# Clears of two widths on GpSimd, block 0's deviations behind all results, and a reordered second-layer head, in a two-layer mixture-of-experts kernel

## The chip, the cores and the metric

The kernel runs on one core of a Trainium2 chip. The metric is device time in microseconds (us) of one execution. The reference's output must be met; one launch computes everything, from the inputs in HBM to the output in HBM.

## What is computed

`x` has 32 sequences of 128 rows of 128 numbers, 4096 tokens. Two layers follow, each a residual step:

```python
x = x + moe0(cond0(x), ...)      # 8 experts, top 2: gelu(x @ W1[e] + b1[e]) @ W2[e] + b2[e], gates normed
h = rnn(x)                       # h_t = tanh(x_t @ Wx + b + h_(t-1) @ Wh), 128 steps in time
x = x + moe1(h)                  # shared SwiGLU expert + top 2 of 8 SwiGLU experts;
                                 # the router sees a layer norm of h
```

Each token goes to its two experts only. So both layers sort tokens by expert: rows are scattered into a region of HBM per expert, read back as slots of 128 rows of one expert, multiplied, and each slot's results are scattered to their tokens' places in HBM.

## The kernel before

The tokens are 8 blocks of 512 (16 time steps of 32 sequences). Five instruction streams, one per engine, are written out by hand in `build`; semaphores tie them together. Each engine works its stream in order.

In the first layer, GpSimd (POOL) sends the rows of the dispatch by indirect DMA (`scatter0`, 64 sends, line 516), then the results of 71 slots (`send_result`, line 550). Ahead of each of these sends stands `rest`: a memset of the unused tile `pause`, 128 columns wide (line 506), and a wait for it. SyncE (SP) loads the slots' rows. PE, ACT and DVE work them in `slots0`; DVE's `gate_result` (lines 1051 to 1054) writes `y_row`, which has 24 places, and POOL sends it off.

The results of one block are read back as `parts` when enough of them have landed: the first 47 results for blocks 0 to 4 (`results_landed(0, DONE[0])`), all 71 for blocks 5 to 7. DVE adds them to `base` (`add_one`, line 1080, `sum_x1`, line 1085), and PE turns a block for the recurrence.

The stream is the recurrence: 8 blocks `i` of 16 steps, in `stream_body` of each engine. A step is a matmul on PE (`rnn_step`) and a tanh on ACT (line 655), which ends in `h_done`. Between the steps stands the work of the block before: shared expert (`pair`, `multiply`, `down1`), router, and dispatch. For the router DVE makes a variance (`variance1`, line 839), POOL turns it into one over the standard deviation (`inv_std`, line 542, tile `rstd`), and DVE goes on with `logits1` (line 847). In DVE's stream the second half of the shared expert's product, `multiply(i - 1, 1)` (line 1094), stands behind that, and ACT's router tanh stands at step 12 among the recurrence's own.

POOL's stream there: `inv_std(0)` stands in the first layer's results, ahead of result 69 of 0 to 70 (`FIRST_STD_AT`). Then come, block by block, `inv_std(i - 1)` and the dispatch sends of earlier blocks (`scatter1`), whose times are given by `scatter_step(m)`: send m waits until the recurrence has done that step. Blocks 0 to 5 (48 sends) go in the stream without a rest. Each send but a block's first two waits until the send of the same pick a tile earlier has landed (`send`). Behind the 48 stand `inv_std(7)`, the 8 sends of block 6, and the results; the 8 sends of block 7 stand ahead of results 8 to 15, one each.

The second layer's slots (`slots1`) are 4 shared slots and 71 expert slots. Its first table of slots (`tables[2]`, made from the counts of blocks 0 to 5 by `sum_table`, lines 1006 to 1010, and `write_table`, lines 1017 to 1028) tells SP which rows to load. SP waits for the table, then for the sends of blocks 0 to 5, and loads rows (line 409). The first 55 results let it read `parts` of blocks 0 to 5, which DVE adds behind slots 61, 64 and 67 (`add_parts`, lines 1204 and 1205); all 71 results let it read blocks 6 and 7, the last work of the kernel.

Of the kernel before, what the change touches and what calls it, by code (L numbers as in the profile page):

```python
# [36 lines left out]
P = 128  # L37
B, T, D = 32, 128, 128
E, HID, TOPK = 8, 256, 2
NC = HID // P  # L40
STEPS = 16
BLK = STEPS * B
TOK = T * B
NB = TOK // BLK
NT = BLK // P
# [14 lines left out]
SPLIT = 6  # L60
# [41 lines left out]
GAP_FILL = 20  # L102


VAR_STEP = 5
ONE_AT = {0: (1,), 1: (4,)}, {0: (2, 3), 2: (5,), 3: (6,), 4: (7,)}


def scatter_step(m):

    return min(2 * STEPS + 3 + 2 * m, STEPS * NB)


POST_AT = {"logits": 3, "one": 4, "two": 5, "gates": 8, "rows": 9, "ranks": 11, "blocks": 14, "slots": 16}
# [17 lines left out]


FIRST_X1_AT, FIRST_TURN_AT = 66, ALL_SLOTS + 3
FIRST_STD_AT = 69
HELD_ROWS = ALL_SLOTS // ROWS_RING * ROWS_RING + -(-BLK // ROW)


# [1 line left out]
FIRST_OUT = 2  # L140


PAUSE = 128


def b_use(n):
# [66 lines left out]
def build(nc, consts, x, fside_BxS_0, cond_1024, L0_cond_coeffs, L0_ffn_Wg, L0_ffn_bg, L0_ffn_W1, L0_ffn_b1,  # L213
# [5 lines left out]
    with ExitStack() as ctx:  # L219
        def sb(name, shape, dt=F32):  # L220
            return ctx.enter_context(nc.sbuf_tensor(name, shape, dt))
# [78 lines left out]
        rt.update({k: sb("rt_" + k, [P, GT, E + 1]) for k in ("d", "th", "num", "den", "e")})  # L300
        rs = {k: sb("rs_" + k, [P, GT]) for k in ("m1", "s1", "s2", "sum", "top", "den", "inv")}
        picks = rt["pick0"], rt["pick1"]
        unused, pause = sb("unused", [P, 1]), sb("pause", [P, PAUSE])
        stats, moments = sb("stats", [P, NT, 6]), sb("moments", [P, NT, 2])
        var, rstd = sb("var", [P, NT]), sb("rstd", [P, NT])
        hrows = [hrow0, hrow1]
# [180 lines left out]
        @block.gpsimd  # L487
        def _(pool):
            pool.memset(prow[:, :], 0.0).then_inc(cleared, 1)

            def factor(n, c):

                pool.wait_ge(poly_ready, 3 * n - c)
                src = scond[:, c, n * STEPS:(n + 1) * STEPS].rearrange("p (q r) -> p r q", q=4)
                pool.tensor_tensor(
                    sfac[:, c, :].rearrange("p (r q b) -> p r q b", r=4, q=4),
                    src.unsqueeze(3).to_broadcast([96, 4, 4, B]),
                    delta[:, :].unsqueeze(1).unsqueeze(1).to_broadcast([96, 4, 4, B]),
                    ALU.mult).then_inc(sfac_ready, 1)

            rests = [0]

            def rest():

                rests[0] += 1
                pool.memset(pause[:, :], 0.0).then_inc(rested, 1)  # L506
                pool.wait_ge(rested, rests[0])

            def send(layer, n, t, k):

                ring = 2 + layer
                q = n % ring
                sent = tiles_on(layer, q, n) + t
                if layer and t:
                    pool.wait_ge(scattered[layer][q][k], 16 * sent)
                pool.indirect_dma_start(regions[layer], bass.IndirectOffsetOnAxis(ap=poss[layer][q][:, t, k:k + 1], axis=0),  # L516
                                        hrows[layer][:, q, t, k, :], None).then_inc(scattered[layer][q][k], 16)

            def scatter0(g):

                pool.wait_ge(z_copied, GROUPS[g][-1] + 1)
                pool.wait_ge(pos_ready[0], g + 1)
                pool.sem_inc(scatter_go, 1)
                for t in range(tiles_of(0, g)):
                    for k in range(TOPK):
                        rest()
                        send(0, g, t, k)

            def scatter1(m):

                n, i = divmod(m, NT * TOPK)
                if i == 0:
                    pool.wait_ge(b_free, b_use(n) + 1)
                    pool.wait_ge(pos_ready[1], n + 1)
                    pool.sem_inc(scatter_go, 1)
                if n < SPLIT:
                    pool.wait_ge(h_done, scatter_step(m) + 1)
                send(1, n, *divmod(i, TOPK))

            def inv_std(n):  # L540
                pool.wait_ge(var_ready, n + 1)
                pool.tensor_tensor(rstd[:, :], var[:, :], const["power"], ALU.pow).then_inc(rstd_ready, 1)

            def send_result(layer, r):

                s, mark = r % OUT_RING, r % OUT_MARKS
                if r >= OUT_MARKS:
                    pool.wait_ge(results_out[mark], 16 * (earlier(layer, mark, OUT_MARKS) + r // OUT_MARKS))
                pool.wait_ge(y_ready[layer], layer * SHARED_SLOTS + r + 1)
                pool.indirect_dma_start(results[layer], bass.IndirectOffsetOnAxis(ap=y_dest[:, s:s + 1], axis=0),  # L550
                                        y_row[:, s, :], None).then_inc(results_out[mark], 16)

            pool.wait_ge(sfac_ready, 3)
            for n in range(1, POOL_FACTORS):
                for c in (2, 1, 0):
                    factor(n, c)
            for g in range(NG):
                scatter0(g)
            for r in range(LAYER_SLOTS[0]):
                if r == FIRST_STD_AT:  # L560
                    inv_std(0)
                rest()
                send_result(0, r)
            m = 0
            for i in range(1, NB):
                if i > 1:
                    inv_std(i - 1)
                while m < SPLIT * NT * TOPK and scatter_step(m) < STEPS * (i + 1) + VAR_STEP:
                    scatter1(m)
                    m += 1  # L570
            inv_std(NB - 1)
            for r in range(LAYER_SLOTS[1]):
                for i, at in enumerate(SCATTER_AT):
                    if at == r:
                        rest()
                        scatter1(SPLIT * NT * TOPK + i)
                rest()
                send_result(1, r)


# [195 lines left out]
        def _(dve):  # L776
# [147 lines left out]
            def gates(layer, n, q):  # L924
                gate_values(layer, n)
                gate_rows(layer, n, q)
# [103 lines left out]
            def make_table(d):  # L1030
                sum_table(d)
                write_table(d)
# [70 lines left out]
            def stream_body(i, p):  # L1103

                post, ahead = i > 0, i + 1 < NB
                if 2 <= i <= SPLIT:
                    positions(1, i - 2, (i - 2) % 3)
                if i == SPLIT + 1:
                    find_blocks(2)
                if post:  # L1110
                    variance1(i - 1, 1 - p)
                if i >= 2:
                    add_shared(i - 2, p)
                for n in ONE_AT[0].get(i, ()):
                    add_one(n)
                if ahead:
                    sum_x1(i + 1)
                if i == 0:
                    split_wgu()
                if post:  # L1120
                    multiply(i - 1, 0)
                    logits1(i - 1)
                    choose(1, i - 1)
                    multiply(i - 1, 1)
                    gates(1, i - 1, (i - 1) % 3)
                for n in ONE_AT[1].get(i, ()):
                    add_one(n)
                if i >= SPLIT:
                    positions(1, i - 1, (i - 1) % 3)
# [36 lines left out]

            def slots1():
                lag, last = DOWN_LAG[1], NB - 1
                sum_table(2)
                for q in range(SHARED_SLOTS + LAYER_SLOTS[1]):  # L1170
                    if q == POST_AT["ranks"]:
                        positions(1, last, last % 3)
                        find_ends(3)
                    multiply_slot(q)
                    if q == 1:
                        write_table(2)
                        add_shared(last - 1, (last - 1) % 2)
                    if q == 2:
                        variance1(last, last % 2)
                    for r in rows_at(q):  # L1180
                        split_turned(r)
                    if q >= lag:
                        finish(q - lag)
                    if q == POST_AT["logits"]:
                        logits1(last)
                    if q == POST_AT["one"]:
                        choose_one(1, last)
                    if q == POST_AT["two"]:
                        choose_two(1, last)
                    if q == POST_AT["gates"]:  # L1190
                        gate_values(1, last)
                    if q == POST_AT["rows"]:
                        gate_rows(1, last, last % 3)
                    if q == POST_AT["blocks"]:
                        find_blocks(3)
                    if q == POST_AT["slots"]:
                        make_table(3)
                for q in range(SHARED_SLOTS + LAYER_SLOTS[1] - lag, SHARED_SLOTS + LAYER_SLOTS[1]):
                    finish(q)
# [457 lines left out]
```

## Time and profile before

| | |
|---|---|
| three runs, us | 477.94, 488.02, 484.48; median 484.48 |
| the profiled execution, its own time | 484.69 us |
| its span, first to last instruction | 482.9 us |
| mean granted TensorE clock, share of full speed | 0.878 |
| busy share of PE, DVE, ACT, POOL | 86%, 70%, 43%, 69% |

The profile is of one execution. Stages by the trace: dispatch of the first layer until 126 us, its slots until about 198 (POOL sends their results until 234), the stream from 207 to 326, the second layer's slots until 466, the end at 483. A line number is that of the kernel before. PE's busy time contains matmuls that run at half clock; "idle before" gives the time in which an engine had nothing to run and what ended it.

### The profile page before, as it was taken

The numbers are of one execution on the slowest core, as the hardware profiler recorded it, in microseconds if no ns is written. First come the engines' busy times: TensorE is split into PE (matmuls) and PEld (weight loads), VectorE is DVE, ScalarE is ACT, GpSimd is POOL, SyncE is SP. The second block draws the span as 40 slices with busy tenths as digits, with TensorE's granted clock in tenths as the row PEclk, the third lists the DMA queues.
The fourth block names the chain that finished last, engine by engine and source line by source line (L and its number), as shares of the span: only waits on it lengthen the run. The fifth ranks groups of instructions, "written<-read, shape, count | busy, mean of one in ns | idle before, by whom it ended". The sixth has DMA issues, their size and how long they took to land.

```text
span 482.9 us, 10404 instructions
## 1 busy us (share of the span) xinstructions
PE 414.3 (86%) x2428; PEld 339.1 (70%) x2428; DVE 339.4 (70%) x1299; ACT 206.9 (43%) x660; POOL 331.0 (69%) x511
## 2 busy tenths in 40 slices
PE   3699896668999999799799999997986999999650
PEld 3376564646999999677688878873775888888540
DVE  4788869397888888662457777786787667767472
ACT  1121204305777777435244555443442555555210
POOL 0547888887888878788345665654566878788880
PEclk9978658577999999889759999998897999999775
DMA  6994111126544442451221111112422443331756
GB/s 152 283 332 148 46 45 44 45 66 127 135 116 105 101 101 62 129 169 48 85 85 34 41 45 39 42 34 69 95 78 56 106 115 95 93 88 57 254 168 196
DMA packets 48152, 49.80 MB, mean 103 GB/s; under 512 B 8627, under 2 KB 37246, under 8 KB 47966
## 3 DMA queue, kind: packets, MB, share of 16 engines
q1 hardware_dynamic: 38680, 30.46, 24.3%
q0 software_dynamic: 8640, 17.84, 11.0%
q10 hardware_dynamic: 774, 0.84, 0.6%
q8 instruction: 23, 0.38, 0.4%
q14 instruction: 35, 0.29, 0.2%
HBM read 27.99 MB, written 21.12 MB: 102 GB/s over the span
## 4 chain that ended last, share of the span: by engine, by line
PE 62%; DVE 13%; POOL 11%; DMA 6%; issue 5%; ACT 1%; SPq 1%; POOLq 0%; DVEq 0%; ACTq 0%
PE banks L1272 51%; PE banks L1276 8%; POOL results L550 5%; POOL regions L516 3%; PE banks L1361 3%; DMA parts<-results 3%; POOL pause L506 2%; DMA results<-y_row,y_dest 2%; DMA base<-in_x 1%; DVE y_row L1054 1%; DVE state_lo L1143 1%; DVE stream L812 0%; DMA regions<-parts,pos 0%; DVE stream L810 0%; DVE stream L816 0%
## 5 line engine op out<-in xcount | busy, mean ns | idle before, releaser
L550 POOL DMA_INDIRECT results<-y_row,y_dest x142 | 140.4, 989 | 44.7 <-POOL pause L506 31.1
L516 POOL DMA_INDIRECT regions<-first_w,pos x64 | 62.7, 980 | 48.7 <-ACT hT L655 21.8
L516 POOL DMA_INDIRECT regions<-parts,pos x64 | 63.6, 993 | 18.3 <-POOL pause L506 18.0
L655 ACT ACTIVATE hT<-banks,pcol 128x32 f32<-128x32 f32 x128 | 36.8, 288 | 61.4 <-PE banks L1272 60.8
L1272 PEld LDWEIGHTS banks<-hT,wh 128*128 128x128 f32 x256 | 43.2, 203 | 24.9 <-ACT hT L655 20.5
L714 ACT ACTIVATE silu_row<-banks 128x256 f32<-128x256 f32 x75 | 28.9, 385 | 69.9 <-PE banks L1272 67.5
L637 ACT COPY act_col<-banks 128x256 f32<-128x256 f32 x146 | 54.1, 371 | 10.7 <-PE banks L1276 10.0
L1276 PE MATMUL banks<-const_sb,act_row 128*128 128x128 f32 x292 | 57.4, 279 | 0.0
L1276 PEld LDWEIGHTS banks<-const_sb,act_row 128*128 128x128 f32 x292 | 42.1, 145 | 18.7 <-issue 2.2
L506 POOL MEMSET pause<- 128x128 f32 x222 | 48.9, 220 | 8.3 <-issue 8.1
L1272 PE MATMUL banks<-hT,wh 128*128 128x32 f32 x256 | 51.7, 285 | 2.1 <-ACT hT L655 2.1
L1150 DVE TENSOR_TENSOR act_row<-silu_row,banks 128x256 f32<-128x256 f32 x75 | 31.4, 420 | 30.8 <-ACT silu_row L714 25.3
L1272 PE MATMUL banks<-wd,act_col 128*128 x284 | 45.2, 284 | 1.0 <-DVE y_row L1054 1.0
L1272 PE MATMUL banks<-first_w,state 128*128 x142 | 44.7, 398 | 0.9 <-ACT state L625 0.4
L1272 PE MATMUL banks<-first_w,act_col 128*128 x284 | 44.7, 281 | 0.3 <-ACT act_col L637 0.2
L1272 PE MATMUL banks<-hT,sw_raw 128*128 128x256 f32 x112 | 41.1, 451 | 0.0
L1272 PEld LDWEIGHTS banks<-wd,act_col 128*128 128x128 f32 x284 | 39.0, 199 | 1.4 <-issue 1.1
L1272 PE MATMUL banks<-wgu_hi,state_hi 128*128 x71 | 35.9, 506 | 4.7 <-DVE act_row L1150 4.2
L1272 PEld LDWEIGHTS banks<-first_w,act_col 128*128 128x128 f32 x284 | 38.1, 195 | 1.0 <-issue 0.8
L631 ACT ACTIVATE act_row<-silu_row 128x256 f32<-128x256 f32 x71 | 29.7, 418 | 14.1 <-DVE silu_row L1039 11.9
L1039 DVE TENSOR_TENSOR silu_row<-banks,first_w 128x256 f32<-128x256 f32 x71 | 29.7, 420 | 5.7 <-issue 3.5
L1272 PE MATMUL banks<-parts,xpow 96*128 96x512 f32 x48 | 32.1, 823 | 0.0
(192 smaller groups left out, 872.8 us busy)
## 6 DMA issues: line engine op xcount, KB each, us to landing
parts<-results SPq DMA_DIRECT2D x16, 512.0 KB, 3.8
hT<-regions SPq DMA_DIRECT2D x71, 65.0 KB, 2.0
wgu<-regions SPq DMA_DIRECT2D x71, 65.0 KB, 2.2
results<-y_row,y_dest POOLq DMA_INDIRECT x142, 2.4
base<-in_x SPq DMA_DIRECT2D x12, 128.0 KB, 3.2
out<-base SPq DMA_DIRECT2D x20, 64.0 KB
regions<-const_sb SPq DMA_DIRECT2D x18, 65.0 KB
first_w<-in_L_ffn_W SPq DMA_DIRECT2D x1, 1024.0 KB, 7.9
```

Of the source, the lines that this page charges most:

```text
L506: pool.memset(pause[:, :], 0.0).then_inc(rested, 1)
L516: pool.indirect_dma_start(regions[layer], bass.IndirectOffsetOnAxis(ap=poss[layer][q][:, t, k:k + 1], axis=0), hrows[layer][:, q, t, k, :] ...
L550: pool.indirect_dma_start(results[layer], bass.IndirectOffsetOnAxis(ap=y_dest[:, s:s + 1], axis=0), y_row[:, s, :], None).then_inc(results ...
L631: nc.scalar.activation(act_row[:, j % ACT_RING, :], silu_row[:, j % SILU_RING, :], ACT.Gelu).then_inc(slot_act[0], 1)
L637: nc.scalar.copy(act_col[:, j % ACT_RING, :], act_turned_ps[:, j % 2, 0:HID]).then_inc(act_copied[layer], 1)
L655: nc.scalar.activation(hT[:, hcols(n, step_col(s), B)], rnn_ps[:, p, step_col(s):step_col(s) + B], ACT.Tanh, bias=pcol[:, ROW_CB:ROW_CB + ...
L714: nc.scalar.activation(silu_row[:, q % SILU_RING, :], up_ps[:, q % 2, 0:HID], ACT.Silu).then_inc(slot_silu, 1)
L1039: dve.tensor_tensor(silu_row[:, j % SILU_RING, :], up_ps[:, j % 2, 0:HID], b1[:, bass.ds(e * HID, HID)], ALU.add).then_inc(biased, 1)
L1150: dve.tensor_tensor(act_row[:, q % ACT_RING, :], silu_row[:, q % SILU_RING, :], up_ps[:, q % 2, HID:2 * HID], ALU.mult).then_inc(slot_act[ ...
L1272: return nc.tensor.matmul(dst, w, v, start=start, stop=stop, **kw)
L1276: ins = nc.tensor.transpose(bank[:, t * P:(t + 1) * P], tile, ident)
L1361: nc.tensor.transpose(turned_ps[:, r % 2, 0:P], rows[layer][:, s, 0:D], ident).then_inc(turned[layer], 1)
```

## The change

- The clear ahead of a result is 256 columns wide in both layers; ahead of a dispatch it stays 128 (`rest` gets a kind).
- `inv_std(0)` goes behind all 71 results of the first layer.
- The last eight sends of blocks 0 to 5 get other steps: 113, 114, 116, 117, 119, 120, 122, 123 in place of 115, 117, 119, 121, 123, 125, 127, 128. With `VAR_STEP` at 4, two of them, not one, stand ahead of `inv_std(6)`.
- Sends of blocks 6 and 7 no longer wait for the one a tile earlier.
- `inv_std(7)` goes behind three sends of block 6.
- DVE makes table 2 whole in the stream's last block, ahead of that block's gates, not around the head of `slots1`.

```diff
-VAR_STEP = 5
+VAR_STEP = 4
...
-    return min(2 * STEPS + 3 + 2 * m, STEPS * NB)
+    last = m - (SPLIT - 1) * NT * TOPK
+    return 2 * STEPS + 3 + 2 * m if last < 0 else STEPS * (NB - 1) + 1 + 3 * last // 2
...
-FIRST_STD_AT = 69
...
-PAUSE = 128
+PAUSE = 128, 256
...
+LAST_STD_BEHIND = 3
...
-            def rest():
+            def rest(kind):
...
-                pool.memset(pause[:, :], 0.0).then_inc(rested, 1)
+                pool.memset(pause[:, 0:PAUSE[kind]], 0.0).then_inc(rested, 1)
...
-                if layer and t:
+                if layer and t and n < SPLIT:
...
             for r in range(LAYER_SLOTS[0]):
-                if r == FIRST_STD_AT:
-                    inv_std(0)
-                rest()
+                rest(1)
                 send_result(0, r)
             m = 0
             for i in range(1, NB):
-                if i > 1:
-                    inv_std(i - 1)
+                inv_std(i - 1)
                 while m < SPLIT * NT * TOPK and scatter_step(m) < STEPS * (i + 1) + VAR_STEP:
                     scatter1(m)
                     m += 1
-            inv_std(NB - 1)
             for r in range(LAYER_SLOTS[1]):
                 for i, at in enumerate(SCATTER_AT):
                     if at == r:
-                        rest()
+                        if i == LAST_STD_BEHIND:
+                            inv_std(NB - 1)
+                        rest(0)
                         scatter1(SPLIT * NT * TOPK + i)
-                rest()
+                rest(1)
                 send_result(1, r)
...
                     multiply(i - 1, 1)
+                    if i == NB - 1:
+                        make_table(2)
                     gates(1, i - 1, (i - 1) % 3)
...
-                sum_table(2)
...
                     if q == 1:
-                        write_table(2)
                         add_shared(last - 1, (last - 1) % 2)
```

POOL at the end of the first layer's results and the start of the stream's sends, in the kernel before (line 506 is the clear, 550 a result's send, 542 `inv_std`, 516 a dispatch send):

```order
L550 DMA results<-y_row,y_dest 17280x128
L542 TENSOR_TENSOR rstd<-var,const_sb 128x4
L506 MEMSET pause 128x128
L550 DMA results<-y_row,y_dest 17280x128
L506 MEMSET pause 128x128
L550 DMA results<-y_row,y_dest 17280x128
L516 DMA regions<-first_w,pos 33920x130
L542 TENSOR_TENSOR rstd<-var,const_sb 128x4
```

The same place in the changed kernel, where lines are three further on:

```order
L509 MEMSET pause 128x256
L553 DMA results<-y_row,y_dest 17280x128
L509 MEMSET pause 128x256
L553 DMA results<-y_row,y_dest 17280x128
L545 TENSOR_TENSOR rstd<-var,const_sb 128x4
L519 DMA regions<-first_w,pos 33920x130
L545 TENSOR_TENSOR rstd<-var,const_sb 128x4
```

Block 0's `inv_std` now stands behind the last result, with two results and two wider clears ahead of it that were behind it.

POOL from the last sends of blocks 0 to 5 to the first sends of block 6, in the kernel before:

```order
L542 TENSOR_TENSOR rstd<-var,const_sb 128x4
L516 DMA regions<-first_w,pos 33920x130 x7
L542 TENSOR_TENSOR rstd<-var,const_sb 128x4
L506 MEMSET pause 128x128
L516 DMA regions<-first_w,pos 33920x130
L506 MEMSET pause 128x128
L516 DMA regions<-first_w,pos 33920x130
```

The same place in the changed kernel:

```order
L545 TENSOR_TENSOR rstd<-var,const_sb 128x4
L519 DMA regions<-first_w,pos 33920x130 x6
L509 MEMSET pause 128x128
L519 DMA regions<-first_w,pos 33920x130
L509 MEMSET pause 128x128
L519 DMA regions<-first_w,pos 33920x130
L509 MEMSET pause 128x128
L519 DMA regions<-first_w,pos 33920x130
L545 TENSOR_TENSOR rstd<-var,const_sb 128x4
```

One of the seven sends has gone ahead of `inv_std(6)`, and `inv_std(7)` stands three sends later.

DVE from the positions of block 6 into the second layer's slots, in the kernel before (945 to 954 end the positions, 1006 to 1010 are `sum_table`, 1150 is a slot's product, 1017 to 1028 `write_table`):

```order
L954 CAST pos<-pos_f 128x8
L1006 TENSOR_TENSOR first_w<-const_sb,ends 128x320
L1008 TENSOR_REDUCE first_w<-first_w 128x40
L1009 TENSOR_TENSOR first_w<-first_w,blocks 128x320
L1010 TENSOR_REDUCE first_w<-first_w 128x40
L1150 TENSOR_TENSOR act_row<-silu_row,banks 128x256 x2
L1017 TENSOR_TENSOR first_w<-const_sb,first_w 128x40
```

The changed kernel, from the second half of block 6's shared product (1095) to the start of its gates (901):

```order
L1095 TENSOR_TENSOR first_w<-first_w,banks 128x512
L1007 TENSOR_TENSOR first_w<-const_sb,ends 128x320
L1009 TENSOR_REDUCE first_w<-first_w 128x40
L1010 TENSOR_TENSOR first_w<-first_w,blocks 128x320
L1011 TENSOR_REDUCE first_w<-first_w 128x40
L1018 TENSOR_TENSOR first_w<-const_sb,first_w 128x40
L1024 TENSOR_SCALAR first_w<-first_w 128x40
L1025 SCALAR_TENSOR_TENSOR first_w<-first_w 128x40
L1026 TENSOR_SCALAR first_w<-first_w 128x40
L1027 TENSOR_SCALAR first_w<-first_w 128x40
L1028 CAST table<-first_w 128x40
L1029 CAST table<-first_w 128x40
```

All eleven instructions of the table now stand ahead of the gates and the positions, and so ahead of the first two slots' products.

## Rows read from the trace of the kernel before

**Rows 1.** The page's chain that ended last, shares of the span by line.

```profile
PE banks L1272 51%; PE banks L1276 8%; POOL results L550 5%; POOL regions L516 3%; PE banks L1361 3%; DMA parts<-results 3%; POOL pause L506 2%; DMA results<-y_row,y_dest 2%; DMA base<-in_x 1%; DVE y_row L1054 1%; DVE state_lo L1143 1%; DVE stream L812 0%; DMA regions<-parts,pos 0%; DVE stream L810 0%; DVE stream L816 0%
```

**Rows 2.** POOL's groups by line and form: count, busy us, mean ns of one.

```profile
L506 POOL MEMSET pause<- 128x128 f32 x222 | 48.9, 220 | 8.3 <-issue 8.1
...
L1648 POOL MEMSET const-uint8-127<- 128x1 uint8 x1 | 0.1, 120 | 0.0
...
L1648 POOL MEMSET const-float32-0.0<- 128x1 f32 x1 | 0.1, 100 | 0.2 <-issue 0.2
```

**Rows 3.** POOL's timeline in the first layer's results: start, duration, operation, [idle before].

```profile
187.89 0.22 POOL L506 MEMSET pause<- 128x128 f32 x1
188.39 0.97 POOL L550 DMA_INDIRECT results<-y_row,y_dest  x1 [0.28 <-POOL pause L506]
189.36 0.22 POOL L506 MEMSET pause<- 128x128 f32 x1
...
194.31 0.97 POOL L550 DMA_INDIRECT results<-y_row,y_dest  x1 [0.28 <-POOL pause L506]
...
228.97 0.97 POOL L550 DMA_INDIRECT results<-y_row,y_dest  x1 [0.28 <-POOL pause L506]
229.96 1.04 POOL L542 TENSOR_TENSOR rstd<-var,const_sb 128x4 f32<-128x4 f32 x1
...
233.00 0.97 POOL L550 DMA_INDIRECT results<-y_row,y_dest  x1 [0.28 <-POOL pause L506]
```

**Rows 4.** Timelines of DVE, PE and ACT: the stream's start, steps, block 1.

```profile
200.41 0.69 DVE L1080 TENSOR_TENSOR parts<-base,parts 128x512 f32<-128x512 f32 x1 [2.46 <-DMA parts<-results]
231.04 0.19 DVE L847 TENSOR_TENSOR rt_logit<-banks,rstd 128x32 f32<-128x32 f32 x1 [4.81 <-POOL rstd L542]
201.98 1.09 PE L1276 MATMUL banks<-const_sb,base 128*128 128x128 f32 x4 [3.07 <-DVE base L1085]
209.16 0.29 ACT L655 ACTIVATE hT<-banks,pcol 128x32 f32<-128x32 f32 x1 [0.50 <-PE banks L1272]
233.52 0.41 PE L1272 MATMUL banks<-hT,wh 128*128 128x32 f32 x2 [2.14 <-ACT hT L655]
```

**Rows 5.** Stretches: length; PE, PEld, DVE, ACT, POOL busy (count); granted clock, DMA share, GB/s.

```profile
202.00:208.00 6.00, 5.82 (x20) 5.02 (x21) 4.39 (x15) 2.63 (x5) 4.89 (x9) 0.50 0.66 213
...
236.00:252.00 16.00, 16.00 (x63) 14.73 (x64) 8.39 (x43) 4.67 (x15) 4.97 (x5) 0.50 0.38 115
252.00:327.00 75.00, 75.00 (x486) 60.23 (x485) 57.58 (x273) 38.65 (x120) 47.35 (x48) 1.00 0.12 39
...
336.00:342.00 6.00, 5.81 (x24) 4.88 (x23) 3.45 (x16) 1.98 (x7) 4.00 (x8) 0.58 0.69 144
```

**Rows 6.** Timelines of POOL, DVE and PE in the second layer's head.

```profile
328.01 0.96 POOL L516 DMA_INDIRECT regions<-first_w,pos  x1 [0.88 <-DMA regions<-first_w,pos]
333.13 1.04 POOL L542 TENSOR_TENSOR rstd<-var,const_sb 128x4 f32<-128x4 f32 x1 [4.15 <-DVE var L839]
328.65 0.75 DVE L1150 TENSOR_TENSOR act_row<-silu_row,banks 128x256 f32<-128x256 f32 x2
330.54 0.18 DVE L1028 CAST table<-first_w 128x40 int32<-128x40 f32 x1
333.75 0.33 PE L1361 MATMUL banks<-const_sb,wgu 128*128 128x128 f32 x1 [2.21 <-DMA wgu<-regions]
336.25 0.79 PE L1272 MATMUL banks<-wgu_hi,state_hi 128*128 x1 [0.19 <-DVE state_lo L1143]
```

**Rows 7.** Timelines of POOL and DVE in the second layer's results.

```profile
363.83 0.97 POOL L550 DMA_INDIRECT results<-y_row,y_dest  x1 [2.82 <-DVE y_row L1054]
446.10 0.97 POOL L550 DMA_INDIRECT results<-y_row,y_dest  x1 [0.28 <-DVE y_row L1054]
453.36 0.69 DVE L1204 TENSOR_TENSOR base<-base,parts 128x512 f32<-128x512 f32 x1 [4.41 <-DMA parts<-results]
470.93 0.97 POOL L550 DMA_INDIRECT results<-y_row,y_dest  x1 [0.28 <-POOL pause L506]
```

More of the change, by code:

```diff
@@ L302, in build @@
         picks = rt["pick0"], rt["pick1"]
-        unused, pause = sb("unused", [P, 1]), sb("pause", [P, PAUSE])
+        unused, pause = sb("unused", [P, 1]), sb("pause", [P, PAUSE[1]])
         stats, moments = sb("stats", [P, NT, 6]), sb("moments", [P, NT, 2])
@@ L574, in _ @@
                     if at == r:
-                        rest()
+                        if i == LAST_STD_BEHIND:
+                            inv_std(NB - 1)
+                        rest(0)
                         scatter1(SPLIT * NT * TOPK + i)
-                rest()
+                rest(1)
                 send_result(1, r)
```

## The prediction

> **What bounds the kernel now.** I read the chain of waits first, then the busy time and clock by stretches, then the timelines of POOL, DVE and PE where the chain leaves PE. The chain lies on PE for most of the span, but 10% of it lies on POOL's sends and clears: the results' sends 5%, the dispatch's 3%, the clears 2% [rows 1]. So POOL is to be read as an engine that ends stages, though it is busy for only 69%.
>
> In the first layer's results POOL runs at a fixed beat. A clear starts the moment the send before it ends and takes 0.22 us, 0.28 us pass, a send takes 0.97: from 187.89 to 189.36 us, 1.47 us a result [rows 3]. Two things wait for the end of this line. The 47th result (194.31) must land before block 0's parts can be read; DVE waits 2.46 us for that read and PE 3.07 us for DVE [rows 3, 4]. That starts the stream. Later DVE waits 4.81 us for `rstd` of block 0, which POOL makes at 229.96 behind the 69th result, and the recurrence stands still: PE is idle for 2.14 us ahead of the step at 233.52 [rows 3, 4]. After it the 16 us from 236 run at a granted clock of 0.50, the 1.2 GHz level [rows 5].
>
> In the second layer's head, POOL stands 4.15 us for block 7's variance, and PE 2.21 us for the first rows, at 333.75 [rows 6]. POOL has caught up with DVE at the eighth result (it waits 2.82 us for `y_row`, 363.83), but not afterwards: DVE waits 4.41 us for `parts`, which the 55th result (446.10) releases, and the 71st (470.93) begins the last piece of the chain [rows 7].
>
> **The change part by part.** The sum starts from the profiled execution's own time of 484.7 us, 0.2 us off the median of the three runs.
>
> *The wider clear.* No row shows one of 256 columns. Clears of one column take 100 to 120 ns, those of 128 columns 220 [rows 2]. From 110 to 220 ns over 127 columns is 0.87 ns a column, so 128 more cost 0.11 us. Nothing hides them: the send waits for the clear, and the clear starts where the last send ends [rows 3]. The bounds are nothing, if the beat of 1.47 us is set by something other than the clear's end, and 0.22 us, if twice the width costs twice the row. A gain is excluded only if sends do not shorten, and none of the rows here bears on that; I take 0.11, worked out from two widths of the same operation on this engine. The dispatch keeps 128 columns and its beat.
>
> The Trainium skill (GPSIMD Engine Reference, section 3.1, Elementwise) puts the best loop of this engine at about 1.8 cycles per element, with 512 elements in 769 ns; by that an estimate for 128 more columns is 0.19 us, and the sum below would be about 511. This trace does not agree: 128 columns with all fixed cost take 0.22 us, and one column 0.10 to 0.12 [rows 2].
>
> *First layer.* `rstd` of block 0 now comes behind 71 results and 71 wider clears: 71 x 0.11 = 7.8 us, and two more results at 1.47 = 2.9 us, together 10.7. It would begin at about 240.7 in place of 229.96. The start of the stream moves too, by 47 x 0.11 = 5.2 us, but that lies inside the 10.7: block 0's own work ends 5.2 us later and then waits about 5.5 us longer for `rstd`, so PE's idle 2.14 us become 7 to 8. Behind POOL's `inv_std(0)` nothing but the stream's first send is queued, which waits for a step of the recurrence. What waits for it is DVE's `logits1`, behind that DVE's second product and ACT's router tanh, and behind both the recurrence. DVE's ring of 24 results hides the slower POOL from the slots: result 66 needs the 43rd send, which ends at about 194 with the wider clears, and the ring is free some 2 us later; DVE reaches that result only shortly before it starts its wait at 198 [rows 4]. So the slots lose nothing. The bounds are 2.9 us (free clears) and 18.5 (0.22 us each). If block 1 were held by something else, the move of `inv_std(0)` would cost nothing; its wait of 4.81 us says otherwise.
>
> *Second-layer head.* The last send of blocks 0 to 5 starts at 328.01, paced by landings [rows 6]. Its step is 5 earlier, and a step takes 0.29 + 0.50 = 0.79 us [rows 4], so it could start 3.9 us earlier; but the sends of one pick still wait for each other, and the last five cannot bunch up. I take 2 us, with 0 and 3.9 as bounds. The table, ready at 330.7 before (330.54 + 0.18), is made ahead of the gates and no longer competes with that send for being the last [rows 6]. On the other side, DVE now does the table's second half ahead of the first two slots' products, where it took the time from 329.4 (328.65 + 0.75) to 330.7 behind them: the products come about 1 us later, at most 1.3, and so does PE's third shared slot. PE then turns its first rows not at 333.75 but some 1.2 us sooner, which is 2.2 of its idle time less the 1 us, and the first expert matmul moves from 336.25 by an estimated 1.6 us, between that and the 2 us of the send. A shorter wait may also spare part of the slow clock: the 6 us from 336 at a mean of 0.58 [rows 5] do what 3.5 us do at full clock, so at most 2.5 us are to be had; I count 0.9. Head: -2.5 us, bounds +1.3 and -4.1.
>
> *Block 6's sends.* They are free of the 4.15 us for block 7's variance and of the waits for landings. They end some 7 us earlier, and this buys nothing on the path: at the eighth result POOL waits for DVE anyway [rows 7]. Table 3 and its rows are needed only at slot 40. I take 0; the other end is -4.15 us, if POOL's lead were kept. `inv_std(7)` comes about 0.7 us later relative to the head, and DVE does not need it before its fourth slot.
>
> *Second-layer results.* From the eighth result on, POOL sets the pace, since before and after the change it is behind DVE until the end. 63 more clears are on the way to the last send: 63 x 0.11 = 6.9 us, bounds 0 and 13.9. DVE's wait for `parts` grows by 47 x 0.11 = 5.2 us, with PE behind it, but that stays inside the 6.9, because POOL's own line is later still.
>
> Sum: 484.7 + 10.7 + 6.9 - 2.5 = 499.8; I say 500 us, which is 3.2% over the median.
>
> **The rivals.**
>
> *Clears cost nothing (not slower).* The place is the beat of 1.47 us on POOL. If what holds a send is the engine behind it, and the clear merely fills time, the 128 extra columns vanish, and only the two results ahead of `rstd` remain: 484.7 + 2.9 - 2.5 = 485. For it: the 0.28 us between clear and send are not explained by the clear's own length. Against it: they follow the clear's end in every row, also where the clear was shorter or longer. It decides if the beat stays at 1.47. With the head's full 4.1 us it gives 483.5.
>
> *The clear doubles.* If 256 columns take 0.44 us, the terms are 15.6 + 2.9 + 13.9 - 2.5, and the time is 514.6. A part of this is open too if sends stretch beside a longer clear. Against it are the short clears of one column [rows 2].
>
> *The clock pays back or charges.* After the first wait the slow stretch lasts about 6 us, after the second 16 [rows 5]. At 63 matmuls in 16 us against 486 in 75, ten slow microseconds hold 39 matmuls that would take 6 at full clock. If the longer idle ends with a short slow stretch, 4 us come back: 496. If another 16 us run slow, some 6 us are lost: 506. Which of the two a longer idle brings, the rows don't say.
>
> **How the numbers follow.** The forecast has a chance of 0.60, with 494 to 506 as its own range, the clock's rival of either sign within it. Clears at no cost get 0.18, a clear that costs nearer to its double 0.14, and 0.08 is left for a gain that I do not see in the rows, such as shorter sends behind longer clears. The range goes from 484 to 511: it takes in the first rival's time and most of the second's. About 2% is what a measurement of this kernel can tell from no change, here 474.8 and 494.2 us. Faster by more needs the last case, 0.07. Within 2% are the free clears and the low edge of the forecast, 0.23. Slower holds the rest, 0.70.
>
> **What would show it.** The clears ahead of results at 0.33 us and POOL's beat at 1.58 would show the price right; 0.22 and 1.47 would make the first rival right. DVE's wait for `rstd` in block 1 should grow from 4.81 to about 10 us, PE's idle time behind it to 7 or 8, and `rstd` should start near 241. In the head, the first expert matmul should follow the end of the recurrence about 1.6 us sooner. The last send should come about 15 us later than 470.93. The prediction is wrong if the beat doesn't change, or if block 1 no longer waits for `rstd` at all.

## The result, and the profile after

The changed kernel takes 496.87 us (median of 10 runs, 495.04 to 500.62), the kernel before 481.0 beside it (10 runs, 477.33 to 488.02). The ratio is 1.034, with a 95% interval of 1.029 to 1.039: slower by 3.4%. The profiled execution took 497.19 us, its span is 495.4 us, its mean granted clock 0.888. That is 12.5 us more span than before, where the medians differ by 15.9, since the profiled execution of before (484.69 us) lay 3.7 us over its kernel's median of 10 runs. The ratios here and below leave out executions more than 1.5% above the fastest of the same kernel; medians and ranges take all of them.

POOL's groups of the changed kernel by line and form (count, busy us, mean ns of one, idle before):

```profile
L553 POOL DMA_INDIRECT results<-y_row,y_dest x142 | 139.6, 983 | 49.3 <-POOL pause L509 29.5 <-DVE y_row L1055 17.4 <-issue 2.3
...
L509 POOL MEMSET pause<- 128x256 f32 x142 | 46.4, 327 | 0.1
L509 POOL MEMSET pause<- 128x128 f32 x80 | 17.5, 219 | 7.6 <-issue 7.4
```

A clear of 256 columns takes 0.327 us where 128 take 0.219 in the same run, so the second 128 columns cost 0.108 us. The sends behind them didn't become shorter: 983 ns, against 989 in the same view of before.

POOL's timeline at the end of the first layer's results, changed kernel:

```profile
237.05 0.97 POOL L553 DMA_INDIRECT results<-y_row,y_dest  x1 [0.28 <-POOL pause L509]
238.02 0.33 POOL L509 MEMSET pause<- 128x256 f32 x1
238.62 0.97 POOL L553 DMA_INDIRECT results<-y_row,y_dest  x1 [0.28 <-POOL pause L509]
...
240.20 0.97 POOL L553 DMA_INDIRECT results<-y_row,y_dest  x1 [0.28 <-POOL pause L509]
241.19 1.04 POOL L545 TENSOR_TENSOR rstd<-var,const_sb 128x4 f32<-128x4 f32 x1
```

The beat went from 1.47 us [rows 3] to 1.57 (237.05 to 238.62), with the same 0.28 us between clear and send, and `rstd` of block 0 from 229.96 to 241.19. What waits for this, on DVE:

```profile
206.11 0.69 DVE L1081 TENSOR_TENSOR parts<-base,parts 128x512 f32<-128x512 f32 x1 [7.62 <-DMA parts<-results]
...
242.27 0.19 DVE L848 TENSOR_TENSOR rt_logit<-banks,rstd 128x32 f32<-128x32 f32 x1 [10.44 <-POOL rstd L545]
```

and on PE:

```profile
207.68 1.09 PE L1277 MATMUL banks<-const_sb,base 128*128 128x128 f32 x4 [8.21 <-DVE base L1086]
...
244.74 0.63 PE L1273 MATMUL banks<-hT,wh 128*128 128x32 f32 x2 [7.76 <-ACT hT L656]
```

Both waits are those of [rows 4], longer: at the stream's start 2.46 us became 7.62, in block 1 4.81 became 10.44, and the step of the recurrence behind it moved by 11.2 us (233.52 to 244.74). The stretches behind that step, changed kernel:

```profile
246.00:252.00 6.00, 6.00 (x31) 5.73 (x31) 2.50 (x14) 1.34 (x4) 0.00 (x0) 0.59 0.41 126
252.00:270.00 18.00, 18.00 (x116) 14.21 (x115) 14.84 (x67) 9.83 (x30) 11.08 (x11) 1.00 0.15 51
```

The granted clock (the first number behind POOL's count) is back at 1.00 from 252 us on, about 7 us after the wait; before, it was 0.50 for 16 us [rows 5]. So 4.7 of the 11.2 us are gone again at the recurrence's last step, which moved by 6.5 (323.76 to 330.29). The gap between the profiles' 12.5 us and the medians' 15.9, 3.4 us, is no larger than this; whether the changed kernel caused it is taken up below.

The second layer's head, PE's timeline of the changed kernel from the recurrence's last step to the first expert matmul:

```profile
330.29 0.41 PE L1273 MATMUL banks<-hT,wh 128*128 128x32 f32 x2
...
337.95 1.12 PE L1273 MATMUL banks<-sw_raw,hT 128*128 128x512 f32 x2 [2.16 <-DVE act_row L1153]
...
341.34 0.33 PE L1362 MATMUL banks<-const_sb,wgu 128*128 128x128 f32 x1 [0.55 <-DMA wgu<-regions]
...
343.08 0.79 PE L1273 MATMUL banks<-wgu_hi,state_hi 128*128 x1 [0.33 <-DVE state_lo L1146]
```

From the last step to the first expert matmul it is 12.79 us, where the trace of before has 12.49 (323.76 to 336.25). The wait for the rows shrank from 2.21 us [rows 6] to a few tenths each; ahead of it stands a wait of 2.16 us for DVE's first products, which was 0.64 before, as PE's timeline of before shows:

```profile
323.76 0.41 PE L1272 MATMUL banks<-hT,wh 128*128 128x32 f32 x2
...
329.12 1.12 PE L1272 MATMUL banks<-sw_raw,hT 128*128 128x512 f32 x2 [0.64 <-DVE act_row L1150]
```

On POOL's timeline of the changed kernel there:

```profile
325.52 1.04 POOL L545 TENSOR_TENSOR rstd<-var,const_sb 128x4 f32<-128x4 f32 x1
...
335.92 0.96 POOL L519 DMA_INDIRECT regions<-first_w,pos  x1 [0.92 <-DMA regions<-first_w,pos]
```

The last send of blocks 0 to 5 starts 5.63 us after the recurrence's last step; before it was 4.25 (323.76 to 328.01). It got no sooner but later. And DVE waits 1.67 us for the `rstd` at 325.52, in front of which the change put a second send (the run with clears of 128 below, with the same order on POOL, doesn't have this wait):

```profile
326.59 0.19 DVE L848 TENSOR_TENSOR rt_logit<-banks,rstd 128x32 f32<-128x32 f32 x1 [1.67 <-POOL rstd L545]
```

The second layer's results, POOL's timeline of the changed kernel at results 7, 54 and 70 (counted from 0), which answer to [rows 7]:

```profile
370.40 0.97 POOL L553 DMA_INDIRECT results<-y_row,y_dest  x1 [2.45 <-DVE y_row L1055]
...
457.60 0.97 POOL L553 DMA_INDIRECT results<-y_row,y_dest  x1 [0.28 <-POOL pause L509]
...
483.39 0.97 POOL L553 DMA_INDIRECT results<-y_row,y_dest  x1 [0.28 <-POOL pause L509]
```

From the eighth result to the last it takes 113.0 us (370.40 to 483.39), before 107.1 (363.83 to 470.93). The last send comes 12.5 us later, which is the whole difference of the spans.

### The profile page after: what moved, and what is told of

Its sections match the earlier page's. It is cut to its first block, busy times and chain, and to the rows that moved or that the text cites. A ratio compares the mean times of both kernels' runs of the same rounds, so it can differ in the third digit from the quotient of the medians.

```text
span 495.4 us, 10391 instructions
## 1 busy us (share of the span) xinstructions
PE 405.4 (82%) x2428; PEld 331.9 (67%) x2428; DVE 338.6 (68%) x1299; ACT 207.3 (42%) x660; POOL 347.6 (70%) x511
## 4 chain that ended last, share of the span: by engine, by line
PE 32%; POOL 5%; DMA 5%; DVE 4%; issue 3%; ACT 1%; SPq 0%; POOLq 0%; DVEq 0%; ACTq 0%
PE banks L1273 27%; POOL results L553 3%; PE banks L1277 3%; DMA parts<-results 2%; DMA regions<-first_w,pos 2%; PE banks L1362 1%; POOL pause L509 1%; DMA results<-y_row,y_dest 1%; DVE y_row L1055 1%; POOL regions L519 1%; DVE state_lo L1146 0%; DMA wgu<-regions 0%; DVE base L1205 0%; DVE act_row L1153 0%; ACT state_hi L708 0%
## 5 line engine op out<-in xcount | busy, mean ns | idle before, releaser
L519 POOL DMA_INDIRECT regions<-parts,pos x64 | 65.5, 1023 | 18.3 <-POOL pause L509 18.3
L509 POOL MEMSET pause<- 128x256 f32 (+1 forms) x222 | 63.9, 288 | 7.7 <-issue 7.4
L1273 PEld LDWEIGHTS banks<-hT,wh 128*128 128x128 f32 x256 | 40.5, 194 | 31.4 <-ACT hT L656 27.7
L1273 PE MATMUL banks<-hT,sw_raw 128*128 128x256 f32 x112 | 38.0, 421 | 0.0
L1273 PE MATMUL banks<-wgu_hi,state_lo 128*128 x71 | 29.2, 411 | 0.0
```

The lines of the kernel that those rows point to most:

```text
L509: pool.memset(pause[:, 0:PAUSE[kind]], 0.0).then_inc(rested, 1)
L1273: return nc.tensor.matmul(dst, w, v, start=start, stop=stop, **kw)
```

## The experiments

Each ratio is to the kernel before, run beside it on the same chip. The theory: the clears' width costs its time in full on POOL's line, the place of block 0's `inv_std` two beats, and the head gains. The main rival for each part stands with it.

**The changed kernel with clears of 128 everywhere.**

```diff
-PAUSE = 128, 256
+PAUSE = 128, 128
```

> The changed kernel with clears of 128 columns ahead of results too; all else as changed. Theory: the wider clears are on the path in both results stages, 71 + 63 of them at 0.107 us (327 ns against 219), so the time falls by about 14 us from the changed kernel's 496.9, to 483, give or take 4 for the clock. Rival: the loss lies in the order (block 0's deviations behind all results, the head), and the clears only fill time; then it stays at 494 or above.

482.15 us (10 runs, 481.33 to 486.05), ratio 1.0072 (1.0037 to 1.0108). All the rest of the change costs 0.7%, at most 1.1%. The wider clears are worth the difference: 2.7% or 12.8 us by the two ratios, 14.7 us by the two medians.

The trace of this run also shows the head at its best. POOL's order is that of the changed kernel, but DVE finds block 6's `rstd` ready; the last send of blocks 0 to 5 starts 3.09 us after the recurrence's last step (before 4.25), and SP's loads of rows begin 6.11 us after it (before 8.05). Still the first expert matmul follows at 12.37 us, against 12.49 before. DVE's products start at 5.91 us in place of 4.89; PE waits for them, and a low clock (0.58) follows on the shared slots' matmuls:

```profile
327.82 1.55 PE L1273 MATMUL banks<-sw_raw,hT 128*128 128x512 f32 x2 [1.65 <-DVE act_row L1153]
```

```profile
327.82:331.60 3.78, 3.78 (x8) 1.77 (x9) 2.59 (x12) 0.82 (x3) 2.69 (x5) 0.58 0.51 123
```

**The kernel before with clears of 256 ahead of results.** The same edit from the other side:

```diff
-PAUSE = 128
+PAUSE = 128, 256
...
-                pool.memset(pause[:, :], 0.0).then_inc(rested, 1)
+                pool.memset(pause[:, 0:PAUSE[kind]], 0.0).then_inc(rested, 1)
```

> The kernel before, with nothing changed but the clears of 256 columns ahead of results. Theory: 14 us over the kernel before, 495 against 481, with POOL's beat at 1.57 us and the 69th result's rstd 7.4 us later. Rival (the order makes the loss): within 3 us of the kernel before.

493.57 us (4 runs), ratio 1.0243 (1.0147 to 1.034). `rstd` of block 0 begins at 237.3, 7.4 us later than before, with result 69 still behind it; DVE's timeline:

```profile
238.40 0.19 DVE L847 TENSOR_TENSOR rt_logit<-banks,rstd 128x32 f32<-128x32 f32 x1 [7.50 <-POOL rstd L542]
```

69 clears at 0.108 us are 7.5. From the eighth result of the second layer to the last it is 113.2 us, 6.1 more than before. The two stretches give 13.5 us, between what the ratios and the medians give.

**The place of block 0's `inv_std`.** First in the changed kernel, put back ahead of result 69:

```diff
             for r in range(LAYER_SLOTS[0]):
+                if r == 69:
+                    inv_std(0)
                 rest(1)
...
-                inv_std(i - 1)
+                if i > 1:
+                    inv_std(i - 1)
```

> The changed kernel with block 0's deviations put back ahead of result 69. Theory: two results at 1.57 us go from the path, 3 us less than 496.9, so 493 to 495, with PE's wait in block 1 falling from 7.8 to about 4.6 us. Rival: block 1's wait is ended by something else, and the time doesn't change.

496.56 us (4 runs, 492.14 to 501.25), ratio 1.0299 (1.0206 to 1.0393): the interval is wider than the effect looked for, and the time decides nothing. In the profile of the execution of 501.25 us DVE waits 5.72 us for `rstd` in block 1 and PE 3.04, against 10.44 and 7.76 in the changed kernel: shorter, as the theory has it. The move was then made alone, in the kernel before, with more runs:

```diff
-                if r == FIRST_STD_AT:
-                    inv_std(0)
...
-                if i > 1:
-                    inv_std(i - 1)
+                inv_std(i - 1)
```

> The kernel before with one edit: block 0's inv_std behind all 71 results. By the theory block 1 waits for that rstd, so two results at 1.47 us, 2.9 us, come onto the path: a ratio of 1.006, rstd at 231 to 233 us, DVE's wait in block 1 at 7 to 8.5 us in place of 4.81, PE's idle time there at 5 to 6 us. The rival, that block 1 is held by something else or that the clock gives the wait back, says a ratio of 1.000 within 0.003.

483.15 us (12 runs) beside 480.47 (17 runs), ratio 1.0045 (1.0011 to 1.0079): 2.2 us by the ratio, 2.7 by the medians. The interval excludes a ratio of 1.000 and holds the 2.9 us (1.006), but its lower end lies within the 0.003 that the rival allows itself. The waits grew as the theory has it, on DVE:

```profile
232.15 0.19 DVE L844 TENSOR_TENSOR rt_logit<-banks,rstd 128x32 f32<-128x32 f32 x1 [8.32 <-POOL rstd L542]
```

and on PE:

```profile
234.62 0.64 PE L1269 MATMUL banks<-hT,wh 128*128 128x32 f32 x2 [5.64 <-ACT hT L652]
```

The 17 us from 235 in this run, and then in the changed kernel with clears of 128:

```profile
235.00:252.00 17.00, 17.00 (x92) 14.51 (x91) 11.68 (x57) 7.13 (x22) 6.50 (x7) 0.78 0.29 93
```

```profile
235.00:252.00 17.00, 16.55 (x86) 14.10 (x87) 11.72 (x58) 7.33 (x24) 5.98 (x6) 0.76 0.32 106
```

The granted clock averages 0.78 and 0.76, between its two levels, behind waits of PE of 5.64 us in both. Shorter waits go both ways: the next run, with a wait of 2.72 us, has 0.81 in the same 17 us, but the run with the table's move alone (further down), whose wait of 2.12 us ahead of the step at 230.82 is close to the 2.14 of before, repeats the slow stretch of before:

```profile
232.32:249.32 17.00, 16.30 (x64) 15.03 (x64) 9.33 (x45) 4.96 (x16) 4.96 (x5) 0.50 0.36 109
```

Nine of the profiles have such a wait in block 1. In the 17 us that begin 1.5 us behind the start of the step after it, three have 0.50 or 0.51 (waits of 2.12, 2.14 and 3.04 us) and six 0.80 to 0.86 (waits of 2.72 to 7.76 us). What decides between the two isn't shown.

**The head alone, in the kernel before.** All edits to `scatter_step`, `VAR_STEP`, the wait in `send`, `inv_std(7)` and the table; clears of 128, block 0's `inv_std` where it was.

```diff
-VAR_STEP = 5
+VAR_STEP = 4
...
-                if layer and t:
+                if layer and t and n < SPLIT:
...
-            inv_std(NB - 1)
...
+                        if i == LAST_STD_BEHIND:
+                            inv_std(NB - 1)
...
+                    if i == NB - 1:
+                        make_table(2)
```

> The kernel before with the changes of the stream's last block and the second layer's head alone (steps of the last eight sends, order of inv_std(6) and inv_std(7), no waits for landings in blocks 6 and 7, table 2 in the stream); clears of 128, block 0's deviations ahead of result 69. The prediction's theory: 2.5 us less than before, 478.5, the first expert matmul some 1.6 us nearer to the recurrence's end. What the changed kernel's trace suggests: the head lost 0.3 us there, so 481 to 482.

480.22 us (10 runs), ratio 1.0001 (0.9963 to 1.0039). The head gains nothing, and in the one trace the first expert matmul comes 13.35 us after the recurrence's last step (319.63 to 332.98). DVE waits 1.40 us for `rstd` in the last block, and PE for DVE:

```profile
327.12 2.08 PE L1276 MATMUL banks<-sw_raw,hT 128*128 128x512 f32 x2 [2.27 <-DVE act_row L1156]
```

**The head in two halves.** One with the table's move only, one with POOL's part only; each was run once, so what counts is its trace and not its time.

```diff
+                    if i == NB - 1:
+                        make_table(2)
                     gates(1, i - 1, (i - 1) % 3)
...
-                sum_table(2)
...
-                        write_table(2)
```

> The kernel before with table 2 made in the stream's last block and nothing else. Read from the profile: the time from the last step of the recurrence to the first expert matmul, 12.5 us in the kernel before. Theory (DVE is busy through this stretch, so the table only changes places with the products): PE waits 1.5 to 2 us for the first product instead of 0.64, rows load at about the old time, 12.5 to 13.3. The prediction's view, by which an earlier table frees the head: 11 or less.

482.06 us. SP's loads of rows begin at 327.65, 6.65 us after the recurrence's last step (321.00), where the trace of before has 8.05 (331.81): the rows do come 1.4 us sooner. But the first expert matmul follows at 12.53 us, against 12.49. PE's timeline shows why:

```profile
327.53 1.64 PE L1272 MATMUL banks<-sw_raw,hT 128*128 128x512 f32 x2 [1.80 <-DVE act_row L1152]
328.96 0.63 PE L1276 MATMUL banks<-const_sb,act_row 128*128 128x128 f32 x2
329.39 1.92 PE L1272 MATMUL banks<-sw_raw,hT 128*128 128x512 f32 x2
```

and so do the stretches of the same work and of what follows it, first in this run, then in the kernel before (granted clock in the column it has in [rows 5]):

```profile
327.53:331.85 4.32, 4.32 (x10) 2.04 (x10) 2.71 (x13) 1.26 (x4) 0.32 (x1) 0.60 0.37 87
331.85:335.00 3.15, 1.98 (x13) 1.57 (x13) 1.40 (x6) 1.27 (x6) 2.14 (x4) 1.00 0.51 114
```

```profile
329.12:331.55 2.43, 2.42 (x8) 1.13 (x8) 2.26 (x10) 0.83 (x3) 0.00 (x0) 1.00 0.08 27
333.75:338.00 4.25, 3.47 (x9) 2.04 (x10) 1.17 (x5) 0.87 (x4) 3.03 (x6) 0.56 0.56 122
```

Before, PE's long wait is the one for rows, and the low clock (0.56) stands behind it. With the table early, the long wait is the one for DVE's products, and the low clock (0.60) stands behind that, on the shared slots' matmuls. The wait has moved ahead of the shared slots' matmuls and the slow stretch onto them; they are not gone.

The other half is POOL's part: the steps, `VAR_STEP`, the wait in `send` and the place of `inv_std(7)`, of which the diff shows the steps.

```diff
-    return min(2 * STEPS + 3 + 2 * m, STEPS * NB)
+    last = m - (SPLIT - 1) * NT * TOPK
+    return 2 * STEPS + 3 + 2 * m if last < 0 else STEPS * (NB - 1) + 1 + 3 * last // 2
```

> The kernel before with POOL's part of the head alone: the steps of the last eight sends, the order of inv_std(6) and inv_std(7), no waits for landings in blocks 6 and 7; table 2 as before. Same reading. Theory: 12.3 to 12.7, since the table at 330.7 still holds the rows; the last send of blocks 0 to 5 starts no more than 1 us sooner than 4.25 us after the last step. The prediction's view: that send 2 us sooner.

480.36 us. The last send starts 3.02 us after the recurrence's last step, 1.2 us sooner than before, and DVE finds block 6's `rstd` ready, though two sends stand ahead of it. The first expert matmul follows that step at 13.24 us, later than expected; the loads of rows begin 8.32 us behind it, since the table, which is ready only at 7.23 us (326.38), still holds them.

**No rest at all, in the kernel before.**

```diff
                 rests[0] += 1
-                pool.memset(pause[:, :], 0.0).then_inc(rested, 1)
-                pool.wait_ge(rested, rests[0])
```

> The kernel before without any clear or wait for it ahead of the sends. It asks what the clears do at all. Theory, if POOL's beat follows its own instructions: 0.97 + 0.30 = 1.27 us a send in place of 1.47 (0.30 is the gap between unrested sends in the stream), so 64 x 0.2 = 13 us off the dispatch, as much off the first layer's results, and most of that off the second's until PE's pace of 1.47 a slot is the limit: 445 to 460 us. Rival, by which the clears are there for a reason: sends without a rest take longer each (0.97 grows), the beat does not fall below 1.4, and the time is 475 or more.

458.46 us (4 runs), ratio 0.957 (0.950 to 0.964). POOL's groups and its timeline:

```profile
L548 POOL DMA_INDIRECT results<-y_row,y_dest x142 | 138.1, 972 | 59.2 <-issue 34.3 <-DVE y_row L1052 24.9
L514 POOL DMA_INDIRECT regions<-parts,pos x64 | 66.2, 1034 | 29.6 <-issue 29.6
```

```profile
151.63 0.96 POOL L548 DMA_INDIRECT results<-y_row,y_dest  x1 [0.30 <-DVE y_row L1052]
152.89 0.95 POOL L548 DMA_INDIRECT results<-y_row,y_dest  x1 [0.30 <-issue]
```

The beat is 1.26 us (151.63 to 152.89); the results' sends take no longer without a clear ahead of them (972 ns, 989 before), the first layer's dispatch sends 1034 ns against 993 to 1023 in the runs with clears. The dispatch's last send starts 8.9 us sooner (116.23 in place of 125.15), less than the 13 that were expected. In the stream's block 1 DVE no longer waits for `rstd`, nor for `parts` on its way into the stream, and the page's chain by engine has 1% on POOL, 11% before:

```profile
PE 72%; DVE 16%; issue 5%; DMA 3%; POOL 1%; SPq 1%; ACT 0%; DVEq 0%; POOLq 0%; ACTq 0%
```

**Clears of one column, in the kernel before.**

```diff
-PAUSE = 128
+PAUSE = 1
```

> The kernel before with clears of 1 column and the wait for them. Theory (each column costs 0.86 ns on the path): the clear takes 0.11 us, the beat 1.36; 64 x 0.11 = 7 us off the dispatch, 7.6 off the first layer's results, up to 7 off the second's: 460 to 466 us. Rival: sends lengthen as the rest shortens, and the time stays within 4 us of the kernel before.

459.06 us (4 runs), ratio 0.957 (0.952 to 0.962): as fast as without, though the group's row shows 0.115 us for each clear, and the beat is 1.35 us.

```profile
L506 POOL MEMSET pause<- 128x1 f32 x222 | 25.5, 115 | 7.0 <-issue 6.8
```

In the second layer the last 63 results take 99.3 us here and 99.2 without clears, against 107.1; in block 1 DVE waits 1.00 us for `rstd` here and finds it ready without clears. So at a beat of 1.35 us or less POOL no longer sets the time of these two stretches. At 1.47 and 1.57 it does.

**The changed kernel without rests.** The edit of the run without rests, made in the changed kernel.

> The changed kernel without any clear or wait between sends. If the clears are the whole of the loss but for the move of block 0's inv_std (two results at 1.26 us, 2.5 us), it lands at 458 to 462 us, a ratio of 0.955 to 0.963, beside 458.5 for the kernel before without clears. If the reordered head costs by itself, it lands at 463 or above; if the head pays once POOL is fast, at 457 or below.

456.64 us (5 runs, 453.74 to 458.35), ratio 0.949 (0.943 to 0.956): 8% under the changed kernel with its clears, and the lowest median of all. In block 1 DVE finds `rstd` ready, so the place of `inv_std(0)` costs nothing there. The median lies 0.4 us under the mark of 457 that was set for a head that pays. Whether it is worth something once POOL is quick stays open all the same: the interval overlaps that of the kernel before without rests (0.950 to 0.964), and head to first expert matmul differs by only 0.24 us in the two traces (12.26 and 12.50).

## Why the prediction was right, and where not

Slower at a chance of 0.70, with 500 us and 494 to 506 for the likeliest case; it is slower, at 496.87.

*The wider clear* held. 0.11 us were predicted and 0.108 are measured; the beat was to be 1.58 and is 1.57. Worked out as 7.8 + 6.9 = 14.7 us on the path, the clears measure 12 to 15 by two experiments from two sides. The rival of free clears (485) falls with the beat, that of the doubled clear (514.6) with 0.327 us in place of 0.44.

*First layer* held, step for step: `rstd` at 241.19 (240.7 predicted), DVE's wait 10.44 (about 10), PE's 7.76 (7 to 8). The two results ahead of `rstd`, 2.9 us, measure 2.2 to 2.7.

*Second-layer results* held: the last 63 results take 5.9 us longer than before by the profiles and 7.2 longer than in the same kernel with clears of 128 (105.8 us), against 6.9. DVE's wait for `parts` at the end of the expert slots, to grow by 5.2, went from 4.41 to 9.19:

```profile
463.99 0.69 DVE L1205 TENSOR_TENSOR base<-base,parts 128x512 f32<-128x512 f32 x1 [9.19 <-DMA parts<-results]
```

*Second-layer head* failed: -2.5 us were predicted, with +1.3 and -4.1 as bounds, and 0 is measured (1.0001, or -1.8 to +1.9 us). Three steps of it went wrong. "I take 2 us" for the last send, with 0 as its worse bound: with the same order on POOL it is 1.4 us later in the changed kernel, 0.9 later with the head alone, and 1.2 sooner with POOL's part alone and with clears of 128, so it is no fixed amount. The price of the products, "about 1 us later, at most 1.3", was right for the table (6.06 us after the recurrence's last step with the table alone, 5.91 with clears of 128, before 4.89), but left out that a second send ahead of `inv_std(6)` can make DVE wait for `rstd`: in the changed kernel 1.67 us, with the products at 7.19, and with the head alone 1.40; the other runs with this order don't have that wait, and what brings it is not shown. And the gain was taken from PE's wait for rows, with "a shorter wait may also spare part of the slow clock", without the wait that grew: with clears of 128 rows load 1.9 us sooner, but PE turns its first ones at 10.28 us in place of 9.99, since the wait now stands ahead of the shared slots' matmuls and the low clock lies on them.

*Block 6's sends* at 0: the last of them starts 5.6 us sooner after the recurrence's last step (19.55 in place of 25.11; "some 7" were forecast), and at the eighth result POOL still waits 2.45 us for DVE, so nothing speaks against 0; but it was tried only together with the rest of POOL's part. `inv_std(7)` comes 2.7 us later after that step, not 0.7, and DVE waits 0.53 us for it.

*The clock.* The forecast named a pay-back of 4 us as a rival within its range, and the profiles differ by 4.7 us in just that place. Whether the longer wait brings it stays open: no run has the half-clock stretch behind a wait of over 3.04 us, but two runs with 2.72 us lack it too. What the runs do show is that the one profiled execution the sum began from was 3.7 us over its kernel's median. From the median, with the terms as measured, the sum is 481.0 + 12.8 to 14.7 (clears) + 2.2 to 2.7 (`inv_std(0)`) + 0 (head) = 496.0 to 498.4, and 496.87 is measured; as the clears' term is itself taken from the changed kernel, this shows only that the parts add up. So the 500 contains two errors that partly cancel, 3.7 too much at the start and 2.5 too little in the head; that it came so near is in part luck. What is left, 0.2 to 2.6 us too much, lies in the clears and in the place of `inv_std(0)`.

## What to carry to other kernels

When a spacer instruction stands in a line that ends stages, price it per use times the uses ahead of each thing that waits, then take it out altogether: here the spacers cost 4% and bought nothing that these runs show. An instruction moved off one wait has to be costed at its new place, too: on an engine that is busy right up to the next handover, the wait moves with it. And a sum should begin at the median of many runs; the slow-clock stretch of the profile that this one began from stands in only three of nine profiles.

## What was not expected of the hardware

Indirect sends issued back to back do not take longer than sends with a clear of 128 or 256 columns between them: 972, 989 and 983 ns for the results. The gap between two bare sends (0.30 us) is about the one between a clear and the send behind it (0.28), so a clear adds little but its own length: a beat of 1.35 us with a clear of 0.115 us, 1.26 without. The first layer's dispatch sends take 1034 and 1011 ns in the two runs without clears, 993 to 1023 in those with, far less of a difference than the clear that went.

In the head the low granted clock moved with PE's long wait: 0.56 behind a wait of 2.21 us for rows, 0.60 behind one of 1.80 us for products, and 1.00 afterwards in the latter run. In the changed kernel a wait of 2.16 us in the same place was not followed by it at once; it came 5 us later, and why is open:

```profile
337.95:340.50 2.55, 2.45 (x9) 1.16 (x9) 1.85 (x7) 0.96 (x4) 1.74 (x3) 1.00 0.25 64
...
343.00:346.00 3.00, 2.92 (x11) 2.53 (x11) 1.05 (x4) 0.93 (x3) 2.43 (x5) 0.52 0.68 154
```
